# Cross-attention with one exponential a unit, and a unit's scores issued together

## The edit

Each unit gets one pair of semaphores (`s_ready`, `e_done`) in place of two. TensorE issues a unit's four scores together once the exponential of the unit before is done; the nine matmuls of the projection stand in one piece between the two units' scores. ScalarE takes all four banks by one exponential. The context splits stand behind the exponentials of units 7, 10 and 13, where they stood between the two exponentials of units 5, 9 and 13.

```diff
-                    def scores(b, i, pair, any_before=True):
+                    def scores(b, i, any_before=True):
                         g, c = i // CB, i % CB
                         if any_before:
-                            pe.wait_ge((ea_done, eb_done)[pair], b * U + i)
-                        if c == 0 and pair == 0:
+                            pe.wait_ge(e_done, b * U + i)
+                        if c == 0:
                             pe.wait_ge(k_stacked[g], b * SD + SD)
-                        for j in (2 * pair, 2 * pair + 1):
+                        for j in range(HG):
                             last = pe.matmul(sbank(j), ks[:, g, j, c * P:c * P + P], qs[:, j, g, :],
                                              start=True, stop=True)
-                        last.then_inc((sa_ready, sb_ready)[pair], 1)
+                        last.then_inc(s_ready, 1)
...
-                                cuts = (0, 2, 4, 7, 9)
-                                for part in range(4):
-                                    if ahead:
-                                        scores(nb, ni + part // 2, part % 2)
-                                    if not end:
-                                        product(b + 1, 1 - par, kind, g, cuts[part], cuts[part + 1])
-                                if not ahead:
-                                    pe.wait_ge(eb_done, b * U + U)
+                                if ahead:
+                                    scores(nb, ni)
+                                if not end:
+                                    product(b + 1, 1 - par, kind, g, 0, 9)
+                                if ahead:
+                                    scores(nb, ni + 1)
+                                else:
+                                    pe.wait_ge(e_done, b * U + U)
...
-                    def exps(b, i, pair, wait_free=True):
+                    def exps(b, i, wait_free=True):
                         n = b * U + i
-                        act.wait_ge((sa_ready, sb_ready)[pair], n + 1)
+                        act.wait_ge(s_ready, n + 1)
                         if wait_free:
-                            if pair == 0:
-                                act.wait_ge(pv_done, n - RING + 1)
-                                act.wait_ge(den_added, n - RING + 2)
-                        act.activation(pr[i % RING][:, 2 * pair:2 * pair + 2, :], ps[:, pair * 1024:pair * 1024 + 1024],
-                                       ACT.Exp).then_inc((ea_done, eb_done)[pair], 1)
+                            act.wait_ge(pv_done, n - RING + 1)
+                            act.wait_ge(den_added, n - RING + 2)
+                        act.activation(pr[i % RING][:, :, :].rearrange("p j t -> p (j t)"), ps[:, 0:2048], ACT.Exp)\
+                           .then_inc(e_done, 1)
...
-                                exps(b, i, 0, free)
-                                if i in (5, 9, 13) and not last:
-                                    if i == 5:
+                                exps(b, i, free)
+                                if i in (7, 10, 13) and not last:
+                                    if i == 7:
                                         act.wait_ge(ctx_loaded, b * 16 + 32)
                                         act.wait_ge(k_made, b * G + G)
-                                    ctx_high(b + 2, par, i // 4 - 1)
-                                exps(b, i, 1, free)
+                                    ctx_high(b + 2, par, i // 3 - 2)
...
-                                dve.wait_ge(eb_done, n + 1)
+                                dve.wait_ge(e_done, n + 1)
```

More of the change, by code:

```diff
@@ L137, in cross_attention @@
             names = ("ctx_loaded", "ch_done", "cl_done", "v_made", "k_made", "v_kept", "kh_kept", "kl_kept",
-                     "sa_ready", "sb_ready", "ea_done", "eb_done", "pv_done", "o_kept", "den_added")
+                     "s_ready", "e_done", "pv_done", "o_kept", "den_added")
             (ctx_loaded, ch_done, cl_done, v_made, k_made, v_kept, kh_kept, kl_kept,
-             sa_ready, sb_ready, ea_done, eb_done, pv_done, o_kept, den_added) = \
+             s_ready, e_done, pv_done, o_kept, den_added) = \
                 [sem(ctx, n) for n in names]
@@ L326, in _ @@
                     pe.wait_ge(q_stacked_pool, 16 * HG)
[L327 to L330, removed]
+                    scores(0, 0, False)
+                    scores(0, 1)
                     def weighted(b, par, i):
```

## What the kernel has to compute

```python
q = layernorm(x) @ Wq + bq          # (512, 512) -> 16 heads of 32
k = ctx @ Wk + bk                   # (8192, 384) @ (384, 512)
v = ctx @ Wv + bv
attn = softmax(clip(q @ k.T * D ** -0.5, -1e4, 1e4))   # per head, over 8192 keys
x = x + (attn @ v) @ Wo + bo
```

## The kernel as it stood

| | before |
|---|---|
| time, median of 3 runs | 1359.33 us (1356.18 to 1361.95) |
| profiled execution: its own time / its span | 1359.79 us / 1358.2 us |
| mean granted TensorE clock | 0.949 of full speed |
| PE busy, share of the span | 1190.2 us, 88% |
| DVE busy | 1113.5 us, 82% |
| ACT busy | 852.0 us, 63% |
| POOL busy | 308.0 us, 23% |
| granted clock in the stretch 200 to 800 us | 1.00 |
| PE, DVE, ACT busy in the stretch 400 to 600 us | 196.5, 174.6, 149.3 us |

### Its profile

How to read it: one execution, slowest core, us unless ns; L and a number is a source line. 1 busy time by engine, 2 the same in 40 slices (tenths; PEclk the granted TensorE clock), 3 DMA queues, 4 the chain that set the end, 5 groups by cost and what they waited for, 6 DMA issues and landing times. The chain is left out here.

```text
span 1358.2 us, 17811 instructions
## 1 busy us (share of the span) xinstructions
PE 1190.2 (88%) x6018; PEld 740.3 (55%) x6018; DVE 1113.5 (82%) x1027; ACT 852.0 (63%) x1126; POOL 308.0 (23%) x153
## 2 busy tenths in 40 slices
PE   6699999999999999999999997586783588888885
PEld 4455555555555555555555542275543466666664
DVE  4498988988898898898898888946945689999997
ACT  3377776777677777777777775215721656666663
POOL 2010110010010010011011001425710444444444
PEclk9799999999999999999999999788875899999999
DMA  6834334433433434334433331438001967777671
GB/s 218 214 88 117 90 92 115 108 89 98 116 93 99 102 93 116 91 89 114 109 89 96 93 94 36 167 76 173 1 0 40 363 238 266 246 248 264 247 247 49
DMA packets 96198, 179.35 MB, mean 132 GB/s; under 512 B 12112, under 2 KB 12640, under 8 KB 96160
## 3 DMA queue, kind: packets, MB, share of 16 engines
q1 hardware_dynamic: 94192, 173.29, 44.1%
q0 software_dynamic: 1968, 5.58, 1.8%
HBM read 97.04 MB, written 2.10 MB: 73 GB/s over the span
## 5 line engine op out<-in xcount | busy, mean ns | idle before, releaser
L519 DVE TENSOR_TENSOR den_acc<-den_acc,probs 128x2048 f32<-128x2048 f32 x192 | 468.6, 2440 | 109.0 <-ACT probs L398 103.7
L398 ACT ACTIVATE probs<-psum 128x1024 f32<-128x1024 f32 x384 | 375.8, 1028 | 168.0 <-PE psum L300 166.6
L300 PE MATMUL psum<-wide,k_stack 128*128 128x512 f32 x1024 | 340.1, 415 | 28.8 <-ACT probs L398 18.0
L300 PEld LDWEIGHTS psum<-wide,k_stack 128*128 128x128 f32 x1024 | 172.5, 189 | 194.2 <-issue 105.6
L169 POOL TENSOR_TENSOR ctx_l<-ctx_raw,ctx_h 128x512 fp32r<-128x512 f32 x48 | 80.7, 1684 | 646.2 <-ACT ctx_h L402 646.2
L337 PE MATMUL psum<-probs,v 128*32 128x512 f32 x1536 | 191.1, 600 | 0.0
L1722 ACT CAST wsplit_h<-w 128x2048 fp32r<-128x2048 f32 x68 | 129.3, 1917 | 59.6 <-PE psum L1571 59.5
L1524 POOL TENSOR_TENSOR wsplit_l<-w,wsplit_h 128x2048 fp32r<-128x2048 f32 x26 | 133.0, 5118 | 142.0 <-ACT wsplit_h L1722 141.8
L519 DVE TENSOR_TENSOR den_acc<-den_acc,x 128x2048 f32<-128x2048 f32 x64 | 146.0, 2282 | 0.1
L398 ACT ACTIVATE x<-psum 128x1024 f32<-128x1024 f32 x128 | 131.2, 1028 | 7.1
L1647 DVE TENSOR_TENSOR wsplit_l<-w,wsplit_h 128x2048 fp32r<-128x2048 f32 x42 | 103.4, 2461 | 1.4 <-ACT wsplit_h L1722 1.3
(11 more groups left out here) (215 smaller groups left out, 1726.6 us busy)
## 6 DMA issues: line engine op xcount, KB each, us to landing
w<-in_w SPq DMA_DIRECT2D x68, 1024.0 KB, 7.1
k_stack<-k_split SPq DMA_DIRECT2D x512, 128.0 KB, 2.7
ctx_raw<-in_ctxT SPq DMA_DIRECT2D x16, 768.0 KB, 4.7
b<-in_b POOLq DMA_DIRECT2D x9, 256.0 KB, 3.4
wide<-qh SPq DMA_DIRECT2D x8, 256.0 KB, 6.8
q_stack_s<-qh_s SPq DMA_DIRECT2D x8, 256.0 KB, 5.4
q_stack_s<-ql_s SPq DMA_DIRECT2D x8, 256.0 KB, 5.8
k_stack_s<-khl_s POOLq DMA_DIRECT2D x8, 256.0 KB, 10.9
```

Source lines behind the costliest of these rows:

```text
L300: last = pe.matmul(sbank(j), ks[:, g, j, c * P:c * P + P], qs[:, j, g, :], start=True, stop=True)
L398: act.activation(pr[i % RING][:, 2 * pair:2 * pair + 2, :], ps[:, pair * 1024:pair * 1024 + 1024], ACT.Exp).then_inc((ea_done, eb_done)[pa ...
L519: dve.tensor_tensor(dacc[:, g, :, :], dacc[:, g, :, :], pr[i % RING][:, :, :], ALU.add).then_inc(den_added, 1)
```

## A guess before measuring

The serial chain of scores, exponential and TensorE restart was taken to bound the loop: 3.22 to 3.44 us a unit, about 6.6 a slot, 52.8 a block, 3.8 more, 61 over 16 blocks. Forecast 1420 us, range 1388 to 1450.

## Measured

Change in run time: +3.0%.

| | before | after |
|---|---|---|
| median | 1357.87 us (4 runs, 1356.18 to 1361.95) | 1399.45 us (4 runs, 1397.89 to 1401.23) |
| ratio to before, 95% interval | | 1.0302 [1.0272, 1.0332], slower |
| profiled execution / its span | 1359.79 / 1358.2 us | 1400.82 / 1399.2 us |
| PE busy, DVE busy, ACT busy | 1190.2, 1113.5, 852.0 us | 1215.1, 1099.2, 837.4 us |
| mean granted TensorE clock | 0.949 | 0.943 |

ScalarE and VectorE have less to do than before, and the kernel is 41.6 us slower. The time went into a wait that repeats 256 times. Here is the timeline of the changed kernel at the place where the earlier trace rows shows the kernel before (L395 are now the exponentials, L335 the weighted sums, L515 the denominators).

What follows compares the result with a forecast made beforehand.

Steps and rivals of the forecast that it cites:

- Scores, exponential and next scores become strictly serial: Cross-attention loop: a unit's four scores, its exponential and the next unit's scores follow strictly; 6.45 to 6.9 us a slot, above TensorE's 5.8.
- The chain is 3.22 to 3.44 us a unit: Cross-attention loop, per unit: first score to exponential 1.24 to 1.39 us, exponential 1.93 to 2.0, TensorE restart 0.05.
- The first part: Chain's first term, first score to exponential: 0.93 or 0.78 us plus two more matmuls at 0.23 each, 1.24 to 1.39.
- the lowest sum: Low end of the chain's sum: 3.22 us a unit, 6.45 a slot, giving 1400 us.
- TensorE's own work is 5.8 us a slot: Cross-attention slot before the change: 403.29 to 409.42 with only 0.31 us waiting for an exponential, so about 5.8 us own work.
- the way to a faster kernel: If exponential and handover took under 2.9 us a unit, TensorE's 5.8 would bound: 46.4 a block, 1318 us.
- A block of the kernel before takes 49.0 us: Cross-attention loop: L380 runs four times a block and 49 times in 600 us, so 49.0 a block, 6.12 a slot.
- The wait of 2.52 us for the context transfer goes: First context split moves from inside unit 5 to behind unit 7; ScalarE's 2.52 us wait, already within the 49.0, should go.
- The same loss in each of 16 blocks: Cross-attention loop: each block 52.8 us, 3.8 more than before, 61 over 16 blocks.
- the stated range: Whole kernel: 1388 to 1450 us around 1420; slower by over 0.5% given 0.85.

## Looking back

### Why the forecast held, and where its sizes were off

The main cause is shown: one exponential over all four score banks leaves no bank that TensorE could refill while ScalarE reads. With the two exponentials and their semaphores put back, and all else of the change kept, the kernel took 1337.51 us instead of 1399.45. So with the context splits at their new place the single exponential costs 62 us. Against the kernel before only 42 of them show, because that kernel lost some 23 us of its own to a wait for the context transfer: with nothing but the splits moved it took 1335.77 us, and 1359.19 as it was. The changed kernel no longer has that loss, wherever the splits stand. The new order of scores and projection costs nothing beside two exponentials, and beside the single one it saves: with the scores spread as before it took 1566.27 us.

- *Scores, exponential and next scores become strictly serial, and this chain outlasts TensorE's own work.* Right. The unit took 3.17 us in the changed kernel: 1.22 from the first score to the exponential and 1.95 from there to the next scores. With the single exponential kept and the projection matmuls put back between the scores, it was 1566.27 us: what goes into the chain goes into the time. The Trainium skill asks for the overlap that was given up here ("Perfetto Trace Analysis", Optimizing Tensor Performance, Matmuls: independent matmul groups should rotate through different PSUM banks, so that emptying one overlaps with the next group's matmuls); this case puts 62 us on it.
- *The chain is 3.22 to 3.44 us a unit, 6.6 a slot, so a block takes 52.8 us.* This is the term that was mis-sized: 3.17, 6.34 and 51.02. The first part was built on two readings of the way from a first score to its exponential, 0.93 and 0.78 us; 0.78 is the usual one (0.78 again in the rows with the pairs put back), so the sum is 0.78 + 0.46 = 1.24, and 1.22 was measured. The exponential had been scaled up to 1.93 from a 512-column copy and a 1024-column exponential; it took 1.88. Together 0.13 us a unit against the 3.3 of the forecast, 33 us over 256 units; the lowest sum, 3.22 a unit and 1400 us, lies nearest. On the exponential, the Trainium skill's formula ("ScalarE: Activation LUTs", What ACT_TABLE_LOAD costs: 186 ns and 0.833 ns a column for immediate scale and bias) would give an estimate of 1.892 us; the rows show 1.885 for 2048 columns, and 1.028 for 1024 against an estimate of 1.039.
- *TensorE's own work is 5.8 us a slot.* Too low. It is 5.97: that is the slot with no wait in it, with the pairs put back. An undisturbed slot of the kernel before, its 0.31 us of waiting included, took 5.98 (exponentials at 404.22 and 410.20), so the wait could not simply be subtracted. This did not enter the sum, but the way to a faster kernel was drawn too well (1318 us).
- *A block of the kernel before takes 49.0 us.* By the additions to the output accumulator it is 49.50; counting instructions in 600 us was one per cent coarse, and that is 8 us over 16 blocks.
- *The wait of 2.52 us for the context transfer goes.* Right, and the wait was worth more than the 1.15 us a block that lay between 49.0 and eight undisturbed slots. With the splits alone moved in the kernel before, a block fell from 49.50 to 47.98 us and the kernel to 1335.77 us. But in the changed kernel the single exponential had all but removed it already, without the move of the splits: the changed kernel takes 1399.45 us as it is and 1401.04 with the splits put back to units 5, 9 and 13. There ScalarE waits only 3.6 us in 600 for the transfer, where it waited 28.2 in the kernel before, since it reaches the split 17.8 us after the block's first exponential instead of 14.9 and the transfer lands at 18.0. What is left of the wait fits into the 1.3 us a unit in which ScalarE waits for scores anyway.
- *The same loss in each of 16 blocks.* Wrong, and it hid the size error of the chain. The 13 steady blocks cost 19.8 us (forecast: 3.8 each, 49), while the start of the loop and the end cost 5.8 and 16.3 (forecast: 3 blocks, 11). In the last block there is no projection left, so the old kernel's slots shrink to 5.28 us (10.56 for two, from 821.90 to 832.46), while the chain keeps its 6.34. In the last two blocks there is also no context left to split, so the old kernel no longer waits for the transfer: the block from the 53rd to the 57th addition takes 47.20 us, and 50.77 in the changed kernel. The two errors have opposite signs; 42 us were measured where 61 had been forecast. That the time fell into the stated range was in part luck: the loss of the steady blocks alone, 1.52 us for each of 16, would have given some 1382 us, below its lower end of 1388.

Both ends also show TensorE's clock. These are stretches of the changed kernel (from and to, length, then busy time and count of PE, PEld, DVE, ACT and POOL, then PEclk, where 1.00 is 2.4 GHz and 0.50 is 1.2 GHz), the first at the start of the loop and the others in its last block:

```profile
68.00:72.00 4.00, 4.00 (x11) 3.11 (x10) 2.25 (x2) 1.88 (x1) 0.00 (x0) 0.50 0.88 262
...
848.00:856.00 8.00, 5.58 (x32) 2.44 (x28) 6.61 (x4) 4.14 (x4) 0.00 (x0) 1.00 0.00 1
856.00:864.00 8.00, 5.75 (x24) 2.34 (x24) 5.40 (x3) 4.04 (x3) 0.00 (x0) 0.79 0.00 0
864.00:872.00 8.00, 4.46 (x25) 1.97 (x26) 5.46 (x5) 5.17 (x3) 0.00 (x0) 0.97 0.00 0
872.00:880.00 8.00, 6.03 (x27) 2.74 (x28) 5.07 (x3) 3.75 (x2) 0.00 (x0) 0.82 0.01 2
```

and these of the kernel before at the same places:

```profile
68.00:72.00 4.00, 4.00 (x26) 1.93 (x25) 3.90 (x2) 2.47 (x4) 0.00 (x0) 1.00 0.69 212
...
824.00:832.00 8.00, 6.53 (x38) 2.65 (x30) 7.31 (x5) 5.32 (x6) 0.00 (x0) 1.00 0.00 0
832.00:840.00 8.00, 6.98 (x44) 2.53 (x46) 7.12 (x5) 6.07 (x7) 0.00 (x0) 1.00 0.01 2
```

At the start of the loop the clock rose to 2.4 GHz 65.5 us into the kernel before and 72.7 us into the changed one, whose first two units took 4.04 us each. The two other kernels with one exponential reached it at 70.9 and 72.0 us, the two others with two exponentials at 62.7 and 63.9. In the last block the kernel before stayed at 2.4 GHz, while the changed kernel fell to 1.2 GHz for part of three of the four stretches shown; two of its slots then took 14.04 us (from 854.57 to 868.61) instead of the 12.7 of two undisturbed ones. The Trainium skill describes a kernel whose clock fell and rose again because TensorE stood idle for short times between groups of matmuls ("TensorE: Matmul & The Clock Gate", A second HAM failure mode: psum-queue depth-cycling). The last block agrees with it (clock 0.79 to 1.00); in the stretch 200 to 800 us, where TensorE also paused ahead of every unit's scores, the granted clock stayed at 1.00. No run takes the clock and the longer chain apart at the two ends, so how the 22 us divide between them stays open.

### What to carry to other kernels

Before two instructions that empty PSUM are merged into one, write down the loop from a bank's first matmul over its emptying back to its next first matmul, and compare it with the producer's own work: merging saved 0.08 us a unit on ScalarE, which was 63% busy, and took away an overlap worth 62 us in all. Time two changes that come in one edit separately, and then together, as they need not add up: here the move of the splits gained 23 us beside two exponentials and nothing beside one. And size the start and the end of a loop by themselves, since the filler work that hides a chain is missing there.

### What was not expected of the hardware

- GpSimd's subtraction over 128 x 512 (the low part of the context) takes between 1.26 and 2.90 us in one and the same kernel. In the kernel before, one that began in a gap of VectorE of 2.70 us (at 620.15; the gap ended at 621.03) took 1.27; in the changed kernel one that began during an addition of 2.29 us (the addition started at 403.95, the subtraction at 404.50) took 2.88. The median went from 1.95 us in the kernel before to 2.89 in the changed one. It cost nothing that shows here: between 60 and 840 us no instruction of the changed kernel waited for its result. Why it takes so different times was not tested.
- An instruction of ScalarE that reads four PSUM banks runs across them without a visible gap: 1.885 us for four banks and 1.028 for two, 0.43 for each bank added.
- TensorE takes over quickly from ScalarE: the next scores' weight load starts 0.05 us after the exponential's end in the rows (407.13 after 405.20 + 1.88). From the first of two score matmuls to their exponential, both matmuls included, it is 0.78 us.
- TensorE's weight loads stand idle for 0.84 us between the last small weight load of the weighted sums (128x32) and the next one of the scores (128x128), with nothing to wait for, and for 0.30 us between two groups of small ones.
